# The experts' second bias moved from a TensorE product to VectorE, and the next tile's expert number read mid-tile

## Chip, cores and metric

One core of one Trainium2 chip runs the kernel. The metric is the device time of one execution in microseconds; the kernel before was timed three times, and once more under the profiler.

## What is computed

A vision tower: patches of 64 images are embedded (197 tokens of 192 numbers for each image, 12,608 in all), go through one attention layer, and then through a feed-forward layer with eight experts. Only the last one matters here. Cut to its core, with `xf` the normalised tokens:

```python
probs = softmax(xf @ switch_w + switch_b)
prob_max, routes = probs.max(-1), probs.argmax(-1)
...
keep = rank < capacity                     # by falling prob_max within each expert
h = gelu(einsum('ecd,edf->ecf', buf[:E], w1) + b1[:, None, :])
o = einsum('ecf,efd->ecd', h, w2) + b2[:, None, :]
y = where(keep[:, None], o[routes, dest_c], xf)
out = y * prob_max[:, None]                # and the result is h_in + out
```

`b2` is a row of 192 numbers for each expert. It is added to the second product of every token that its expert keeps, and so reaches the output times the token's probability.

## The kernel before

**Stages.** The image stage takes the first 1350 us or so: embedding, attention, routing and the writing of one record per token to DRAM, sorted by expert. A short planning stage follows: VectorE counts, in 23 bisection steps (line 1663 and those around 1723), the probability from which each expert is full, while the weights of the experts are loaded and each is split into a high and a low float16 half (ScalarE lines 1493 to 1495 make the high halves, GpSimd lines 1419 to 1423 the low ones; `weights`, `lows`). Then comes the tile stage, which this change is about: 57 tiles of 256 tokens, each of one expert.

**The order of the tile stage.** Every engine runs its own `step(s, p, r, q)` for s = 0 to 60 through `run_tiles`: eight steps written out, six rounds of a hardware loop with eight steps in its body (r = 0 to 7), and the rest written out. Semaphores tie the engines together. A tile passes through the steps like this, s being the tile's own number plus the offset:

- offset 0: SP reads the row number with `value_load` (line 1393) and loads the tile's records into `xr` (1395). VectorE normalises them into `xn4` (`normed`, line 1640, two instructions). ScalarE rounds them into the high half of `st4` (lines 1515 and 1516). VectorE makes the remainder (`remainder`, line 1648).
- offset 1: TensorE transposes `st4` (`turned`, line 1575, eight products), and ScalarE copies the result into `xt4` (line 1523).
- offset 2: TensorE reads the tile's expert number into a register with `value_load` (line 1587) and makes 30 products with the weights `w1s` of that expert into three PSUM banks (line 1597). ScalarE applies gelu to each bank (`gelu`, 1502, into `hf`) and rounds it (`high`, 1507, into `hh`). VectorE takes the low half of each third (`low`, 1766, into `hl`).
- offset 3: TensorE makes `y` in PSUM bank 7, for two halves t of 128 tokens. For each of them one product of `oneh` with the split bias `b2s` comes first (line 1609), then 18 products with `w2s` (line 1613). GpSimd works out `keepp` (1444 to 1459), the token's probability where it is kept. VectorE makes `base` (1791, two instructions), the part of the result that doesn't need `y`.
- offset 4: VectorE writes `orow = y * keepp + base` (line 1776, two instructions), and GpSimd sends it to the output by an indirect DMA (1465).

The order of one step on VectorE is therefore: `orow` of tile s-4, `xn4` of tile s, the first two thirds of `hl` of tile s-2, the remainder of tile s, the last third of `hl`, `base` of tile s-3. On ScalarE: gelu and rounding of the first third of tile s-2, `st4` of tile s, second third, `xt4` of tile s-1, last third. Both engines take their instructions strictly in this order. The waits that matter:

```python
act.wait_ge(S["xn4"], 2 * (s + 1))            # ScalarE, ahead of st4 of tile s
dve.wait_ge(S["hh"], 3 * (s - 2) + 1 + i)     # VectorE, ahead of low(i)
dve.wait_ge(S["based"], 2 * (s - 3))          # VectorE, ahead of orow
wait(pe, S["fin"], 2 * (s - 3))               # TensorE, ahead of y: bank 7 has been read
```

**Where the bias comes from.** SP loads `b2` into two partitions of `fb2`, which GpSimd has cleared; ScalarE rounds it into `b2s` (line 1490, ahead of its work for expert 2), GpSimd takes the low half (line 1429, behind its work for expert 2). `oneh` is a matrix of ones, so the product adds both halves to all 128 tokens.

## Time and profile before

| | |
|---|---|
| median of three runs | 1846.15 us (1843.81 to 1847.18) |
| the profiled execution | 1848.7 us |
| its span, first to last instruction | 1846.9 us |
| TensorE busy, share of the span | 89% |
| VectorE / ScalarE / GpSimd busy | 78% / 69% / 72% |
| granted TensorE clock, mean over the span | 0.954 of full |

The shares are means over three stages with different limits. The tile stage fills the last fifth or so of the span (about 1437 to 1847 us) and must be read by itself. TensorE's matmuls overlap each other in the profile: the duration of one is its latency, and what it costs is the distance from its start to that of the next.

### The profile page before, as it was taken

Reading aid. Unit: us, or ns where it says so; the run is one execution under the profiler, and the core shown is the slowest. Engines: PE = TensorE matmul, PEld = TensorE weight load, DVE = VectorE, ACT = ScalarE, POOL = GpSimd, SP = SyncE. Lnnn points to the kernel's source line nnn. Section 1 sums busy time; section 2 is a strip of 40 time slices with the busy share of each in tenths; the row PEclk is TensorE's granted clock in tenths of the full one; section 3 lists DMA queues with packets and bytes.
Section 4 is the critical chain, followed back from the end, with each engine's and each line's share of the span. In section 5 each row is a group of like instructions: output and inputs, shape, how many; then the busy total and the mean of one; then the engine's idle time right before and its main releaser. Section 6 shows DMA issues by size and latency. Waiting matters only on the chain. (4 is left out here: it accounts for less than half of the span.)

```text
span 1846.9 us, 64746 instructions
## 1 busy us (share of the span) xinstructions
PE 1646.8 (89%) x19512; PEld 1275.2 (69%) x19513; DVE 1446.5 (78%) x4036; ACT 1275.2 (69%) x2413; POOL 1328.1 (72%) x2410
## 2 busy tenths in 40 slices
PE   6789999999999999999999999998732999999998
PEld 5566766766667667667676676676422899999997
DVE  5578888888888888888888888888468566666665
ACT  2477777777777777777777777776422767677774
POOL 6557777777777787777777877775267467777776
PEclk9799999999999999999999999999755899999999
DMA  7122222222222222222222222221055121111110
GB/s 167 42 59 71 54 69 62 55 74 55 61 71 53 66 66 53 73 58 58 73 53 63 69 53 72 59 53 31 11 167 154 30 61 53 53 53 50 55 54 20
DMA packets 132649, 117.90 MB, mean 64 GB/s; under 512 B 11887, under 2 KB 126318, under 8 KB 132586
## 3 DMA queue, kind: packets, MB, share of 16 engines
q1 hardware_dynamic: 118665, 95.89, 21.1%
q0 software_dynamic: 11616, 19.61, 3.2%
q10 hardware_dynamic: 2304, 1.61, 0.3%
q8 instruction: 34, 0.56, 0.1%
q14 instruction: 30, 0.24, 0.0%
HBM read 86.01 MB, written 35.52 MB: 66 GB/s over the span
## 5 line engine op out<-in xcount | busy, mean ns | idle before, releaser
L1128 DVE TENSOR_REDUCE mx<-ps 128x4 f32<-128x788 f32 x384 | 374.6, 976 | 33.3 <-PE ps L873 20.0
L582 ACT ACTIVATE pt<-ps 128x788 f32<-128x788 f32 x384 | 318.4, 829 | 85.9 <-PE ps L793 85.5
L765 PE MATMUL ps<-wfs,xs 121*128 121x193 f16 x3072 | 307.3, 251 | 5.9 <-DVE xs L1022 3.3
L765 PEld LDWEIGHTS ps<-wfs,xs 121*128 121x128 f16 x3072 | 253.7, 99 | 37.1 <-issue 32.6
L1766 DVE TENSOR_TENSOR hl<-hf,hh 128x512 f16<-128x512 f32 x171 | 120.6, 705 | 138.8 <-ACT hh L1507 138.8
L1597 PE MATMUL ps<-xt,w1s 128*128 128x256 f16 x1710 | 198.4, 274 | 2.0 <-issue 1.9
L1465 POOL DMA_INDIRECT out_dram<-orow,xr x114 | 127.6, 1119 | 95.7 <-DVE orow L1776 66.8
L739 PE MATMUL ps<-wst,t 128*128 128x384 f16 (+1 forms) x1280 | 192.2, 289 | 3.7 <-DVE rb L1135 3.4
L808 PE MATMUL ps<-pt,va 128*32 128x197 f32 (+1 forms) x3072 | 170.2, 339 | 19.9 <-ACT pt L582 19.9
L793 PE MATMUL ps<-q2t,kms 64*128 64x197 f16 x1536 | 133.5, 250 | 57.3 <-ACT pt L582 54.2
L1613 PE MATMUL ps<-w2s,hh 128*128 x1368 | 181.1, 247 | 0.0
L1597 PEld LDWEIGHTS ps<-xt,w1s 128*128 x1710 | 164.7, 98 | 23.7 <-issue 3.6
L1502 ACT ACTIVATE hf<-ps 128x512 f32<-128x512 f32 x171 | 100.5, 588 | 108.3 <-PE ps L1597 108.3
L1613 PE MATMUL ps<-w2s,hl 128*128 x684 | 168.3, 246 | 0.0
L746 PE MATMUL ps<-idh,qks 128*128 128x128 f16 (+1 forms) x2304 | 165.5, 210 | 2.5 <-DVE hx L1108 1.4
L468 POOL DMA_INDIRECT records<-rec,idx x128 | 133.5, 1043 | 35.5 <-issue 32.3
L746 PEld LDWEIGHTS ps<-idh,qks 128*128 128x128 f16 (+1 forms) x2304 | 121.3, 98 | 48.9 <-issue 28.6
L793 PEld LDWEIGHTS ps<-q2t,kms 64*128 64x128 f16 x1536 | 48.3, 94 | 135.6 <-issue 77.2
L439 POOL TENSOR_TENSOR qks<-qk,qks 128x192 f16<-128x192 f32 x256 | 135.7, 550 | 7.9 <-ACT qks L612 7.9
L873 PE MATMUL ps<-kms,qt 64*128 64x197 f16 x1536 | 132.8, 251 | 6.6 <-DVE mx L1128 5.2
L1613 PEld LDWEIGHTS ps<-w2s,hh 128*128 128x128 f16 x1368 | 126.1, 97 | 9.8
L612 ACT ACTIVATE qks<-qk 128x384 f16<-128x384 f32 x128 | 66.4, 519 | 94.5 <-DVE qk L1145 94.5
(259 smaller groups left out, 4132.0 us busy)
## 6 DMA issues: line engine op xcount, KB each, us to landing
xb<-in_xt_dram SPq DMA_DIRECT2D x63, 741.1 KB
xr<-records SPq DMA_DIRECT2D x57, 196.0 KB, 2.4
hp<-hx SPq DMA_DIRECT2D x64, 96.0 KB
hr<-hp SPq DMA_DIRECT2D x64, 96.0 KB
f<-in_L_ffn_w_dram SPq DMA_DIRECT2D x8, 576.0 KB, 6.2
hp<-hx SPq DMA_DIRECT2D x64, 51.0 KB
hr<-hp SPq DMA_DIRECT2D x64, 51.0 KB
f<-in_L_ffn_w_dram SPq DMA_DIRECT2D x8, 384.0 KB, 3.7
```

The source lines that it names most:

```text
L439: pool.tensor_tensor(qks[:, 1 - p, t, HEADS * w:HEADS * (w + 1), 1 + w, :], src[:, w, :, :], hi[:, w, :, :], ALU.subtract).then_inc(S["qk_ ...
L468: pool.indirect_dma_start(records, bass.IndirectOffsetOnAxis(ap=idx[:, p, t:t + 1], axis=0), rec[:, p, t, :], None, bounds_check=EXPERTS * ...
L582: act.activation(pt[:, :, 2 * u:2 * u + 2, :].rearrange("p k c n -> p c k n"), ps[:, 2:4, 0:2 * TOK].rearrange("p c (k n) -> p c k n", k=2 ...
L739: last = pe.matmul(o, t1[:, q, a, t * P:(t + 1) * P], wst[:, w, c:c + n], start=(i == 0), stop=(i == 4))
L746: last = pe.transpose(half[:, i, t * P:t * P + n], qks[0:n, q, t, h:h + 2, :, :].rearrange("p h s r -> p (h s r)"), idh[0:n, 0:n])
L765: last = pe.matmul(ps[:, 6, t * 256:t * 256 + D + 1], xs[:, a, k, t * P:(t + 1) * P], wfs[:, w, k, :], start=(k == 0 and j == 0), stop=(k ...
L793: last = pe.matmul(ps[:, 2 + i, kt * TOK:(kt + 1) * TOK], kms[r, 1 - p, u, kt * P:(kt + 1) * P], q2t[r, u, 0:TOK], start=True, stop=True)
L808: last = pe.matmul(ps[32 * i:32 * i + 32, 5, 0:TOK], va[0:n, 1 - p, kt, 4 * g + i, :], pt[0:n, kt, 4 * g + i, :], start=(kt == 0), stop=(k ...
L873: last = pe.matmul(ps[:, i, q * TOK:(q + 1) * TOK], qt[r, u, q * P:(q + 1) * P], kms[r, p, u, 0:TOK], start=True, stop=True)
L1128: dve.tensor_reduce(mx[:, :, 2 * u:2 * u + 2].rearrange("p q i -> p i q"), ps[:, 0:2, 0:2 * TOK].rearrange("p i (q n) -> p i q n", q=2), A ...
L1597: last = pe.matmul(ps[:, 1 + 3 * p + f // 2, (f % 2) * PT:(f % 2 + 1) * PT], w1s[:, bass.ds(e, 1), w * FF + f * P:w * FF + (f + 1) * P], x ...
L1613: last = pe.matmul(y, a[:, 1 - p, at:at + P], w2s[:, bass.ds(e, 1), (2 * f + w) * D:(2 * f + w + 1) * D], start=False, stop=(f == FT - 1 a ...
```

## The change

- TensorE no longer makes the two bias products of a tile; the first product with `w2s` starts the accumulation. `b2s` is gone, and with it ScalarE's and GpSimd's instructions that made it and GpSimd's clearing of `fb2`.
- `fb2` is now filled in all 128 partitions by one broadcast DMA, which SP issues behind the weights of the last expert and ahead of the loads of the tiles. VectorE waits for it once, ahead of its first step.
- VectorE, behind the two `base` instructions of a step, reads the expert number of tile s-3 with a `value_load` and adds `fb2[expert] * keepp` to `base`, in two further instructions, each behind a wait for the first one of its half. The wait ahead of `orow` asks for four increments a tile.
- TensorE reads the expert number of the next tile behind the fourth of the six groups of five products (f = 3), except in the last step of a round of the loop (r = 7), behind which it is read at the step's start as before.

```diff
--- before.py
+++ after.py
@@ -209,7 +209,6 @@
         fb2 = sb("fb2", [P, EXPERTS, D])
         w1s = sb("w1s", [P, EXPERTS, 4 * FF], F16)
         w2s = sb("w2s", [P, EXPERTS, FT * 2 * D], F16)
-        b2s = sb("b2s", [P, EXPERTS, D], F16)
 
         xn4 = sb("xn4", [P, 4, 2, D])
         st4 = sb("st4", [P, 2, 2, 2, 256], F16)
@@ -1373,10 +1372,8 @@
             weights(1)
             sp.wait_ge(S["plan"], PLAN["b1_lo"])
             sp.dma_start(bflat.rearrange("s (p n) -> p s n", p=P), b1s[:, :, :]).then_inc(S["b1_out"], 16)
-            sp.wait_ge(S["f_zero"], 3)
-            for r in (0, 32):
-                sp.dma_start(fb2[r:r + 1, :, :], b2.rearrange("(a e) d -> a e d", a=1)).then_inc(S["b2_in"], 16)
             sp.wait_ge(S["b1_out"], 16)
+            sp.wait_ge(S["f_zero"], 2)
             for i, r in enumerate((64, 96)):
                 sp.dma_start(w1s[r:r + 1, :, 3 * FF:4 * FF], bflat[i:i + 1, :].rearrange("a (e n) -> a e n", e=EXPERTS)).then_inc(S["b1_back"], 16)
             sp.wait_ge(S["padrec"], 1)
@@ -1384,6 +1381,7 @@
                 sp.dma_start(records[DUMMY + t * P:DUMMY + (t + 1) * P, :], padrec[:, :]).then_inc(S["pad_out"], 16)
             for e in range(2, EXPERTS):
                 weights(e)
+            sp.dma_start(fb2[:, :, :].rearrange("p e d -> p (e d)"), b2.rearrange("e d -> (e d)").partition_broadcast(P)).then_inc(S["b2_in"], 16)
             sp.wait_ge(S["tail_out"], 32 * EXPERTS)
             sp.wait_ge(S["pad_out"], 32)
             sp.wait_ge(S["plan"], PLAN["rows"])
@@ -1401,10 +1399,9 @@
         def _(pool):
             early_done(pool)
             pool.memset(padrec[:, :], 0.0).then_inc(S["f_zero"], 1)
-            pool.memset(fb2[:, :, :], 0.0).then_inc(S["f_zero"], 1)
+            pool.wait_ge(S["f_zero"], 1)
+            pool.memset(w1s[64:P, :, 3 * FF:4 * FF], 0.0).then_inc(S["f_zero"], 1)
             pool.wait_ge(S["f_zero"], 2)
-            pool.memset(w1s[64:P, :, 3 * FF:4 * FF], 0.0).then_inc(S["f_zero"], 1)
-            pool.wait_ge(S["f_zero"], 3)
             pool.memset(st4[:, :, :, :, :], 0.0).then_inc(S["st4_zero"], 1)
             pool.wait_ge(S["st4_zero"], 1)
             pool.memset(st4[:, :, :, 0, D:256:32].rearrange("p a t c -> p (a t) c"), 1.0).then_inc(S["st4"], 1)
@@ -1422,13 +1419,7 @@
                 pool.wait_ge(S["f_lo"], 3 * e + 2)
                 pool.tensor_tensor(hi2[:, :, 1, :], f2[:, q, :, :], hi2[:, :, 0, :], ALU.subtract).then_inc(S["f_lo"], 1)
             pool.wait_ge(S["padrec"], 1)
-            for e in range(3):
-                lows(e)
-            pool.wait_ge(S["b2_hi"], 1)
-            pool.wait_ge(S["f_lo"], 9)
-            pool.tensor_tensor(b2s[32:64, :, :], fb2[32:64, :, :], b2s[32:64, :, :], ALU.subtract).then_inc(S["b2_lo"], 1)
-            pool.wait_ge(S["b2_lo"], 1)
-            for e in range(3, EXPERTS):
+            for e in range(EXPERTS):
                 lows(e)
             pool.wait_ge(S["plan"], PLAN["tables"])
 
@@ -1486,8 +1477,6 @@
                         end = act.value_load(tails[0:1, n:n + 1], min_val=0, max_val=DUMMY - PT)
                         for t in range(2):
                             act.dma_start(records[bass.ds(end + t * P, P), :], padrec[:, :]).then_inc(S["tail_out"], 16)
-                    act.wait_ge(S["b2_in"], 32)
-                    act.activation(b2s[:, :, :], fb2[:, :, :], ACT.Copy).then_inc(S["b2_hi"], 1)
                 act.wait_ge(S[f"f_in{q}"], 64 * (e // 2 + 1))
                 hi1, hi2 = w1s[:, e, :], w2s[:, e, :].rearrange("p (f s d) -> p f s d", f=FT, s=2)
                 act.activation(hi1[:, 0:FF], f1[:, q, 0, :], ACT.Copy).then_inc(S["f_hi"], 1)
@@ -1581,7 +1570,6 @@
             pe.wait_ge(S["f_hi"], 3 * EXPERTS)
             pe.wait_ge(S["f_lo"], 3 * EXPERTS)
             pe.wait_ge(S["b1_back"], 32)
-            pe.wait_ge(S["b2_lo"], 1)
 
             def step(s, p, r, q):
                 load = lambda n: pe.value_load(expt[0:1, bass.ds(n, 1)], min_val=0, max_val=EXPERTS - 1)
@@ -1589,7 +1577,7 @@
                 if within(s, 1) and not (isinstance(s, int) and s == 1):
                     turned(s, p)
                 if within(s, 2):
-                    e = expert["last"] = load(s - 2)
+                    e = expert["last"] = expert["next"] if r != 0 and "next" in expert else load(s - 2)
                     pe.wait_ge(S["xt4"], s - 1)
                     wait(pe, S["hf"], 3 * (s - 3))
                     for f in range(FT):
@@ -1599,6 +1587,8 @@
                                              start=(i == 0), stop=(i == 4))
                         if f % 2 == 1:
                             last.then_inc(S["h_ps"], 1)
+                        if f == FT // 2 and r != 7 and within(s, 1):
+                            expert["next"] = load(s - 1)
                 if within(s, 3):
                     e = expert["before"]
                     pe.wait_ge(S["hh"], 3 * (s - 2))
@@ -1606,12 +1596,11 @@
                     wait(pe, S["fin"], 2 * (s - 3))
                     for t in range(2):
                         y = ps[:, 7, t * D:(t + 1) * D]
-                        pe.matmul(y, oneh[:, :], b2s[:, bass.ds(e, 1), :], start=True, stop=False)
                         for f in range(FT):
                             at = f * PT + t * P
                             for i, (a, w) in enumerate(((hh, 0), (hh, 1), (hl, 0))):
                                 last = pe.matmul(y, a[:, 1 - p, at:at + P], w2s[:, bass.ds(e, 1), (2 * f + w) * D:(2 * f + w + 1) * D],
-                                                 start=False, stop=(f == FT - 1 and i == 2))
+                                                 start=(f == 0 and i == 0), stop=(f == FT - 1 and i == 2))
                     last.then_inc(S["y_ps"], 1)
             run_tiles(pe, step)
 
@@ -1757,6 +1746,7 @@
             remainder(1, 1)
             dve.wait_ge(S["sums"], SUMS["table"])
             dve.tensor_copy(tct[:, :, :], table[:, 2:4, :]).then_inc(S["plan"], 1)
+            dve.wait_ge(S["b2_in"], 16)
 
             def step(s, p, r, q):
                 def low(i):
@@ -1767,7 +1757,7 @@
 
                 ahead = isinstance(s, int) and s < 2
                 if within(s, 4):
-                    dve.wait_ge(S["based"], 2 * (s - 3))
+                    dve.wait_ge(S["based"], 4 * (s - 3))
                     dve.wait_ge(S["y_ps"], s - 3)
 
                     if not isinstance(s, int) or s >= 6:
@@ -1789,6 +1779,12 @@
                     dve.wait_ge(S["kept"], 9 * (s - 3) + 9)
                     for t in range(2):
                         dve.scalar_tensor_tensor(out=base[:, (r + 1) % 4, t, :], in0=xn4[:, (r + 1) % 4, t, :], scalar=keepp[:, (r + 1) % 4, 1, t:t + 1], in1=x[:, t, 0:D],
+                                                 op0=ALU.mult, op1=ALU.add).then_inc(S["based"], 1)
+                    e = dve.value_load(expt[0:1, bass.ds(s - 3, 1)], min_val=0, max_val=EXPERTS - 1)
+                    for t in range(2):
+                        dve.wait_ge(S["based"], 4 * (s - 3) + 1 + t)
+                        dve.scalar_tensor_tensor(out=base[:, (r + 1) % 4, t, :], in0=fb2[:, bass.ds(e, 1), :].rearrange("p e d -> p (e d)"),
+                                                 scalar=keepp[:, (r + 1) % 4, 0, t:t + 1], in1=base[:, (r + 1) % 4, t, :],
                                                  op0=ALU.mult, op1=ALU.add).then_inc(S["based"], 1)
             run_tiles(dve, step)
```

**VectorE, one step inside the loop body, from the base of tile s-3 to the normalising of the next tile.** `base`, `orow`, `xn`, `hl` are the tiles named above; ISA and REGISTER_ALU are work of the engine's sequencer. Before:

```order
L1791 SCALAR_TENSOR_TENSOR base<-xn,keepp,xr 128x192 [waits kept]
L1791 SCALAR_TENSOR_TENSOR base<-xn,keepp,xr 128x192
L1776 SCALAR_TENSOR_TENSOR orow<-ps,keepp,base 128x192 [waits y_out1,y_ps,based]
L1776 SCALAR_TENSOR_TENSOR orow<-ps,keepp,base 128x192
L1640 TENSOR_SCALAR xn<-xr 128x192 [waits x_lo,x_hi,x4_in7]
L1640 TENSOR_SCALAR xn<-xr 128x192
```

The same place in the changed kernel (its lines are 10 lower here):

```order
L1781 SCALAR_TENSOR_TENSOR base<-xn,keepp,xr 128x192 [waits kept]
L1781 SCALAR_TENSOR_TENSOR base<-xn,keepp,xr 128x192
L1783 REGISTER_ALU
L1783 TENSOR_LOAD expt
L1783 ISA x2
L1785 REGISTER_ALU
L1786 ISA [waits based]
L1786 SCALAR_TENSOR_TENSOR base<-fb,keepp,base 128x192
L1785 REGISTER_ALU
L1786 SCALAR_TENSOR_TENSOR base<-fb,keepp,base 128x192 [waits based]
L1760 REGISTER_ALU
L1766 SCALAR_TENSOR_TENSOR orow<-ps,keepp,base 128x192 [waits y_out6,y_ps,based]
```

A load of the expert number and two instructions now stand between `base` and `orow`; `orow` and the normalising of the next tile stay behind them.

**TensorE, the start of a tile's 30 products inside the loop body.** Before:

```order
L1575 MATMUL ps<-idh,st 128x128 [waits xt4,x_hi]
L1575 MATMUL ps<-idh,st 128x128 x7
L1587 ISA
L1587 TENSOR_LOAD expt
L1587 ISA x2
L1597 ISA [waits hf,xt4]
L1597 MATMUL ps<-xt,w1s 128x256
```

In the changed kernel the load stands in the middle of the products of the tile ahead:

```order
L1585 ISA
L1585 MATMUL ps<-xt,w1s 128x256
L1575 ISA
L1575 TENSOR_LOAD expt
L1575 ISA x2
L1585 ISA
L1585 MATMUL ps<-xt,w1s 128x256
L1585 ISA
L1585 MATMUL ps<-xt,w1s 128x256 x2
```

The load moved from between the transposes and the products to behind the 20th of the 30 products.

## Rows read from the trace of the kernel before

**Rows 1.** Busy time by stage: us, busy (x count) per engine, PEclk, DMA share, GB/s
```profile
100.00:1280.00 1180.00, 1104.82 (x14094) 801.48 (x14095) 1029.22 (x3006) 898.00 (x1749) 900.31 (x1614) 1.00 0.24 61
1443.00:1830.00 387.00, 384.12 (x4199) 351.61 (x4200) 251.82 (x550) 275.74 (x498) 273.06 (x594) 1.00 0.18 51
```
**Rows 2.** Timeline of TensorE, one tile: start us, us, engine, line, operation, count
```profile
1598.32 0.61 PE L1575 MATMUL ps<-idh,st 128*128 128x128 f16 x8
1598.77 3.44 PE L1597 MATMUL ps<-xt,w1s 128*128 128x256 f16 x30
1602.04 0.25 PE L1609 MATMUL ps<-b2s,oneh 128*128 x1
1602.12 0.33 PE L1613 MATMUL ps<-w2s,hh 128*128 x2
```
**Rows 3.** Who waited for whom, 1450 to 1840 us: total us, times, longest
```profile
DVE hl L1766 <- ACT hh L1507: 130.3, 166, 1.4
ACT hf L1502 <- PE ps L1597: 104.7, 55, 2.5
```
**Rows 4.** Timeline of VectorE in step 30, from last third to last third
```profile
1632.74 0.73 DVE L1766 TENSOR_TENSOR hl<-hf,hh 128x512 f16<-128x512 f32 x1 [0.85 <-ACT hh L1507]
...
1634.92 0.66 DVE L1640 TENSOR_SCALAR xn<-xr 128x192 f32<-128x192 f32 x2
...
1639.61 0.72 DVE L1766 TENSOR_TENSOR hl<-hf,hh 128x512 f16<-128x512 f32 x1 [0.90 <-ACT hh L1507]
```
**Rows 5.** Timeline of ScalarE in the same step, first and last link
```profile
1635.66 0.51 ACT L1515 ACTIVATE st<-xn 128x384 f16<-128x384 f32 x1
...
1638.94 0.63 ACT L1507 ACTIVATE hh<-hf 128x512 f16<-128x512 f32 x1
```
**Rows 6.** Timeline of VectorE in an ordinary step
```profile
1598.20 0.69 DVE L1766 TENSOR_TENSOR hl<-hf,hh 128x512 f16<-128x512 f32 x1 [0.90 <-ACT hh L1507]
1598.82 0.73 DVE L1791 SCALAR_TENSOR_TENSOR base<-xn,keepp,xr 128x192 f32<-128x192 f32 x2
1599.59 0.74 DVE L1776 SCALAR_TENSOR_TENSOR orow<-ps,keepp,base 128x192 f32<-128x192 f32 x2
1600.25 0.66 DVE L1640 TENSOR_SCALAR xn<-xr 128x192 f32<-128x192 f32 x2
```
**Rows 7.** VectorE's last third in step 3, and in step 56
```profile
1451.05 0.69 DVE L1766 TENSOR_TENSOR hl<-hf,hh 128x512 f16<-128x512 f32 x1 [0.90 <-ACT hh L1507]
...
1820.90 0.73 DVE L1766 TENSOR_TENSOR hl<-hf,hh 128x512 f16<-128x512 f32 x1 [0.90 <-ACT hh L1507]
```
**Rows 8.** The line of TensorE's load, 1597 to 1599 us: ns min/median/max, starts
```profile
L1587 PEldq TENSOR_LOAD <-expt x1: 300/300/300, 1597.7 to 1597.7; - x1
L1587 PEldq SEQ_ASSERT  x1: 18/18/18, 1598.3 to 1598.3; - x1
```
**Rows 9.** Groups by line: busy us, mean ns of one, idle us before, releaser
```profile
L1791 DVE SCALAR_TENSOR_TENSOR base<-xn,keepp,xr 128x192 f32<-128x192 f32 x114 | 42.3, 410 | 0.6 <-POOL keepp L1459 0.6
```
**Rows 10.** ScalarE's loads of such a register (line 1486)
```profile
L1486 ACTq TENSOR_LOAD <-tails x8: 290/395/632, 1364.7 to 1377.2; - x8
```
**Rows 11.** Planning stage, timelines of ScalarE and GpSimd: the making of b2s
```profile
1379.08 1.48 ACT L1490 ACTIVATE b2s<-fb 128x1536 f16<-128x1536 f32 x1 [11.90 <-issue]
...
1389.10 3.08 POOL L1429 TENSOR_TENSOR b2s<-fb,b2s 32x1536 f16<-32x1536 f32 x1
```
**Rows 12.** End of the planning stage, timelines of VectorE and GpSimd
```profile
1426.01 3.11 DVE L1735 TENSOR_TENSOR_SCAN tied<-onef,scr 128x788 f32<-128x788 f32 x1
1429.05 2.64 DVE L1640 TENSOR_SCALAR xn<-xr 128x192 f32<-128x192 f32 x2
...
1427.55 3.74 POOL L1423 TENSOR_TENSOR w2s<-f,w2s 128x1152 f16<-128x1152 f32 x1
```
**Rows 13.** DMA: the expert's second weights (page), and SP's first tile loads
```profile
f<-in_L_ffn_w_dram SPq DMA_DIRECT2D x8, 576.0 KB, 6.2
...
L1395 SPq DMA_DIRECT2D xr<-records x8: 372/373/397, 1416.8 to 1424.8; - x8
```

## The prediction

> **What bounds the kernel now.** The change touches only the tile stage and the planning stage ahead of it, so I read those by themselves. First the busy times by stage: between 1443 and 1830 us TensorE is busy for 384 of 387 us at the full granted clock (1.00, the 2.4 GHz level), VectorE for 252, ScalarE for 276, GpSimd for 273 [rows 1]. By that view TensorE is the bound and VectorE has a third of its time free. TensorE's timeline agrees: transposes, 30 products and the products of y follow each other without a gap, 8 x 0.056 + 30 x 0.109 + 38 x 0.083 = 6.85 us a tile [rows 2].
>
> Second, who waited for whom: the waits of the stage are ScalarE's gelu for TensorE (1.9 us a tile) and VectorE's `hl` for ScalarE (2.3 us a tile in three pieces) [rows 3]. Idle time of that size looks like room for more work on VectorE. It is room only if it lies where the work is put, so the third view is the order of one step on VectorE and ScalarE together [rows 4, 5]. There is a ring in it. VectorE's last third of `hl` (1632.74) is followed by `base`, `orow`, and the normalising of the next tile, done at 1634.92 + 0.66 = 1635.58. ScalarE's `st4` needs that and starts at 1635.66; behind it, in order, stand gelu and rounding of the second third, the copy of `xt4`, and gelu and rounding of the last third, which ends at 1639.57. VectorE's next last third needs that and starts at 1639.61. The ring closes in one step: 2.84 + 0.08 + 3.95 = 6.87 us, and in this step nothing in it waits for TensorE. In an ordinary step the VectorE part is 1600.25 + 0.66 - 1598.20 = 2.71 us [rows 6], so the ring needs 2.71 + 0.08 + 3.95 = 6.74 us; I take 6.75. It runs 53 times between step 3 and step 56, in 1820.90 - 1451.05 = 369.85 us, which is 6.98 us a step [rows 7].
>
> So two limits lie close together: TensorE, 6.85 us plus what the ends of the loop's rounds cost it, and the ring, 6.75 us. VectorE's idle time lies elsewhere, between the thirds of `hl`.
>
> **What the change removes from TensorE.** Two products a tile, each 0.083 us from start to start (1602.04 to 1602.12, rounded) [rows 2]: 0.166 us a tile, so that its own limit falls to about 6.69 us, or 57 x 0.166 = 9.5 us in all. That is the most the removed products can give.
>
> **The load in the middle of the products.** Today the load's work in TensorE's sequencer lasts from 1597.7 (the load, 0.30 us) to 1598.3 (its check), and with the address worked out ahead of it I estimate 0.75 us [rows 8]. It runs while products of y and transposes are under way, and the 30 products follow the transposes without a gap [rows 2]. It is hidden now, and the two loads at the start of a round stay where they are. Moving it is worth nothing where it was hidden. If the sequencer is less than 0.75 us ahead at the new place it can cost up to that much a tile, but TensorE will have 7.5 - 6.7 = 0.8 us a tile free by the sum below. I take 0. Without that cover the bounds are 0 and 57 x 0.4 = 23 us (half of the load not covered).
>
> **What the change adds to VectorE.** Two instructions of the form of `base` (scalar times tensor plus tensor, 128 x 192, float32, all in SBUF). They stand inside the ring, between `base` and `orow`. One takes 0.41 us and a pair 0.73 us, so that they start 0.73 - 0.41 = 0.32 us apart where nothing is waited for; call it 0.33. `orow`, which waits for the second one (started at 1598.82 + 0.32 = 1599.14), starts at 1599.59, 0.45 us behind it [rows 6, 9]. If the new pair flows at 0.33 us it adds 0.66 us; if each one waits out its predecessor it adds 2 x 0.45 = 0.90 us. The load ahead of it takes the sequencer some 0.75 us on TensorE [rows 8]; the load alone took 0.29 to 0.63 us on ScalarE [rows 10]. VectorE's sequencer has pushed `base` soon after the last third starts (an estimate: 0.3 us in, since `base` waits for nothing that is late), so the load is through some 1.05 us in and the wait and the address a further 0.2 to 0.3 us; the earliest start of the new pair is 0.62 + 0.33 + 0.33 = 1.28 us in. That is a near thing, and I take 0.78 us, the middle of the two ends.
>
> **The sum of the tile stage.** The ring grows to 6.75 + 0.78 = 7.53 us and becomes the limit, TensorE's 6.69 us being well below it. 53 x 7.53 = 399.1 us against 369.85: **+29.2 us**. With 6.74 + 0.66 it is +22.4, with 6.86 + 0.90 it is +41.4.
>
> **The planning stage.** ScalarE loses 1.48 us ahead of expert 2 and GpSimd 3.08 us behind it [rows 11]. Loads of later experts wait for those halves, so GpSimd should be done some 4 us earlier than 1427.55 + 3.74 = 1431.29 [rows 12]. VectorE's scan ends at 1429.12; the two normalisings behind it take 2.64 us where the same pair takes 0.66 us elsewhere, and end with GpSimd's last instruction [rows 6, 12]. With GpSimd out of the way I take **-2.0 us**, the bounds being 0 and -2.0, since the scan itself hangs on VectorE's own counting. The broadcast of `b2` is 128 x 6144 bytes = 768 KB; 576 KB land in 6.2 us, so 8.3 us in proportion [rows 13]. SP issues it behind the last weights, near 1416.8 where its tile loads begin now; VectorE asks for it behind its first two tiles' normalising, which begins at 1429.05 [rows 12, 13]. I cost it at nothing, the cover being 12 us less 8.3; without cover it costs up to about 4 us once. The last three tiles' y, behind the ring, is shorter by 0.5 us at most; I take **-0.2 us**.
>
> **Total**: 29.2 - 2.0 - 0.2 = +27.0 us. The profiled execution took 1848.7 us (span 1846.9), so 1875.7 on its scale; the median of the runs shown is 2.55 us lower, so the forecast is 1846.15 + 27.0 = **1873.2 us**.
>
> **The rule that reads it otherwise.** [rows 1] alone show TensorE at 99% and VectorE at 65% of the stage. The Trainium skill, Perfetto Trace Analysis, "Identifying the Most-Contended Engine", says to take the engine with the highest occupancy (for TensorE the share of weight loads) as the bottleneck and to optimise it first. By that rule this change takes work from the right engine and the time falls by 9.5 us; by the rows of the ring it rises. The same page, "Optimization Strategy", asks what a gap waits for, and that is the view I go by. I give the first rule's outcome a chance of its own:
>
> **Rival 1, TensorE stays the bound: faster.** If the ring had slack that I don't see (say, if ScalarE's `st4` could wait without pushing what is behind it), the two products count in full: -9.5 - 2.0 = -11.5 us, 1834.7 us. For it speaks that in most steps the ring waits 0.2 to 0.3 us for TensorE's gelu input; against it that the smallest distance from `xn4` to `st4` is 0.08 us, so that 0.7 us more doesn't fit. It decides at an addition of 6.98 - 6.75 = 0.23 us to the ring: below that the change gains. The pair alone is three times that. Chance 0.09.
>
> **Rival 2, VectorE's load is not hidden: slower still.** If the load begins only when the second `base` is done (0.41 us behind its start), or VectorE's sequencer is slower by as much, the new pair starts 0.41 + 0.75 = 1.16 us behind that start, and `orow` 1.16 + 0.33 + 0.45 = 1.94 us behind it where it is 0.45 now: 1.49 us a step. 53 x 8.24 = 436.7, +66.9 - 2.2 = +64.7 us, 1910.8 us. Against it: TensorE's load runs beside its products [rows 8]. Chance 0.09.
>
> **Rival 3, the two sides cancel**, by a partly absorbed pair (0.23 us a step): within 0.2%. Chance 0.02. A clock that falls because TensorE idles 11% of the time I count within the forecast's tail: in the image stage it was busy 94% and had the full clock throughout [rows 1].
>
> **The numbers.** Forecast 0.80, all of it slower; rivals 0.09, 0.09, 0.02. A measurement of this kernel can tell 0.2% (3.7 us) from no change: faster 0.09, same 0.02, slower 0.89. The forecast's own ends are 1846.15 + 22.4 - 2.2 = 1866 and 1846.15 + 41.4 = 1888. The range takes in a ring that is a little shorter than read and a load that is partly late: 1859 to 1900 us; rivals 1 and 2 lie outside.
>
> **What the profile after would show.** Right: ScalarE now waits for `xn4` ahead of `st4` in every step; the distance between last thirds is about 7.5 us; TensorE has gaps of 0.8 us a tile, ahead of y (waiting for `orow`) or ahead of the transposes; the first normalising takes 0.66 us. Wrong: last thirds 6.8 us apart and TensorE without gaps (rival 1), or the new pair starting over a microsecond behind the second `base` (rival 2). If TensorE stops in the middle of the 30 products for longer than its free 0.8 us, the moved load is what I mis-costed.

## The result, and the profile after

The changed kernel takes 1867.59 us (median of four runs, 1865.68 to 1871.90) beside 1846.66 us of the kernel before (four runs, 1843.81 to 1848.55): a ratio of 1.0112 with a 95% interval of 1.0097 to 1.0128. It is slower, by 20.9 us between the medians, where 27.0 us were forecast. The profiled execution took 1867.33 us, with a span of 1865.5 us against 1846.9 us. Where do these 18.6 us lie? The image stage ends 1.0 us later, the planning stage (from its first instruction on VectorE to the first product with `w1s`) takes 82.9 us instead of 87.3, and the tile stage behind that takes 432.0 us instead of 409.9: +1.0 - 4.4 + 22.1, with the rounding.

Busy times by stage of the kernel after, with the columns of [rows 1]:

```profile
1443.00:1845.00 402.00, 385.98 (x4022) 324.39 (x4022) 277.56 (x648) 276.81 (x490) 266.24 (x584) 1.00 0.17 49
```

TensorE is busy for 386 of 402 us, 96%, where it was 384 of 387 [rows 1]. VectorE is busy for 278 of 402 us, 69%, so by this view it still has nearly a third of its time free. The granted clock is at its full level in both.

The waits of the kernel after, 1450 to 1858 us (us in total, times, longest):

```profile
DVE hl L1756 <- ACT hh L1496: 121.8, 111, 1.4
POOL out_dram L1456 <- DVE orow L1766: 97.4, 53, 12.5
ACT hf L1491 <- PE ps L1585: 69.7, 54, 1.8
ACT st L1504 <- DVE xn L1629: 49.9, 52, 1.3
PEld ps L1585 <- issue: 24.3, 46, 0.7
```

The fourth row is the new one. ScalarE's `st4` now waits for VectorE's normalising in 52 steps, 0.96 us each in the mean. Its wait for TensorE (third row) has shrunk from 104.7 to 69.7 us [rows 3]. The ring read in [rows 4, 5] has closed in every step from s = 5 on. Here is one, first on VectorE, from the last third of `hl` of one step to that of the next:

```profile
1602.66 0.73 DVE L1756 TENSOR_TENSOR hl<-hf,hh 128x512 f16<-128x512 f32 x1 [0.90 <-ACT hh L1496]
1603.31 0.74 DVE L1781 SCALAR_TENSOR_TENSOR base<-xn,keepp,xr 128x192 f32<-128x192 f32 x2
1603.97 0.74 DVE L1786 SCALAR_TENSOR_TENSOR base<-fb,keepp,base 128x192 f32<-128x192 f32 x2
1604.74 0.74 DVE L1766 SCALAR_TENSOR_TENSOR orow<-ps,keepp,base 128x192 f32<-128x192 f32 x2
1605.40 0.66 DVE L1629 TENSOR_SCALAR xn<-xr 128x192 f32<-128x192 f32 x2
...
1610.06 0.72 DVE L1756 TENSOR_TENSOR hl<-hf,hh 128x512 f16<-128x512 f32 x1 [0.90 <-ACT hh L1496]
```

and on ScalarE:

```profile
1606.10 0.52 ACT L1504 ACTIVATE st<-xn 128x384 f16<-128x384 f32 x1 [0.53 <-DVE xn L1629]
...
1609.40 0.63 ACT L1496 ACTIVATE hh<-hf 128x512 f16<-128x512 f32 x1
```

From 1602.66 the normalising is done at 1605.40 + 0.66 = 1606.06, `st4` starts at 1606.10, ScalarE's last rounding ends at 1610.03, and the next last third starts at 1610.06: 3.40 + 0.04 + 3.96 = 7.40 us. Against [rows 6] one distance on VectorE has grown: from the second `base` (1603.31 + 0.33) to `orow` it is 1.10 us, where it was 0.45. The new pair adds 0.65 us. (From the last third to `base` it is 0.65 us here and 0.62 in that row, as in other steps of both kernels.) The 53 steps from step 3 to step 56 take 393.50 us (1446.71 to 1840.21) against 369.85 [rows 7], +23.65 us.

The load of the register is hidden. In VectorE's sequencer (ns min/median/max, first and last start):

```profile
L1783 DVEq TENSOR_LOAD <-expt x57: 299/305/550, 1446.7 to 1855.7; - x57
L1783 DVEq FUSED_REGOPS  x57: 190/190/210, 1447.3 to 1856.0; - x57
```

It takes 0.3 us, and the address 0.2 us, but the new pair starts 1603.97 - 1602.66 = 1.31 us into the ring, directly behind the second `base`.

### The profile page after: what moved, and what is told of

Its sections match the earlier page's. It is cut to its first block and busy times, and to the rows that moved or that the text cites. A ratio compares the mean times of both kernels' runs of the same rounds, so it can differ in the third digit from the quotient of the medians.

```text
span 1865.5 us, 64991 instructions
## 1 busy us (share of the span) xinstructions
PE 1655.0 (89%) x19398; PEld 1254.2 (67%) x19399; DVE 1475.0 (79%) x4151; ACT 1279.6 (69%) x2412; POOL 1319.2 (71%) x2408
## 5 line engine op out<-in xcount | busy, mean ns | idle before, releaser
L1585 PE MATMUL ps<-xt,w1s 128*128 128x256 f16 x1710 | 205.0, 274 | 12.6 <-issue 12.6
L1585 PEld LDWEIGHTS ps<-xt,w1s 128*128 x1710 | 159.5, 98 | 46.5 <-issue 25.0
```

Of the source, the lines that this page charges most:

```text
L1585: last = pe.matmul(ps[:, 1 + 3 * p + f // 2, (f % 2) * PT:(f % 2 + 1) * PT], w1s[:, bass.ds(e, 1), w * FF + f * P:w * FF + (f + 1) * P], x ...
```

## Experiments

Eleven kernels were run. Each is timed against the kernel before on the same chip (its medians there were 1846.34, 1846.74 and 1847.12 us). "53 steps" is the same measure as above: 369.85 us before, 393.50 us after.

| kernel | median us | ratio to before (95%) | planning us | 53 steps us |
|---|---|---|---|---|
| before | 1846.66 | 1 | 87.3 | 369.85 |
| after | 1867.59 | 1.0112 (1.0097 to 1.0128) | 82.9 | 393.50 |
| e1_load_back | 1867.42 | 1.0108 (1.0092 to 1.0125) | 84.6 | 393.53 |
| e2_load_moved_only | 1851.49 | 1.0034 (1.0021 to 1.0048) | 84.2 | 374.29 |
| e3_no_dve_load | 1868.49 | 1.0120 (1.0105 to 1.0136) | 82.7 | 393.52 |
| e4_pair_twice | 1902.79 | 1.0312 (1.0295 to 1.0329) | 82.8 | 428.4 |
| e5_both_out | 1840.12 | 0.9959 (0.9946 to 0.9972) | 82.6 | 367.23 |
| e6_both_out_load_back | 1835.53 | 0.9939 (0.9925 to 0.9954) | 82.4 | 362.93 |
| e7_before_base_out | 1846.54 | 0.9991 (0.9981 to 1.0002) | 85.3 | 369.26 |
| e8_no_bias_products | 1840.17 | 0.9964 (0.9951 to 0.9977) | 88.5 | 363.3 |
| e9_before_pool_waits | 1844.97 | 0.9988 (0.9979 to 0.9996) | 84.4 | 369.78 |
| e10_best_pool_waits | 1833.96 | 0.9933 (0.9918 to 0.9947) | 81.4 | 362.87 |
| e11_best_late_load | 1837.14 | 0.9945 (0.9931 to 0.9959) | 82.2 | 364.27 |

**Is it the pair, or its load?** e3_no_dve_load takes VectorE's register load out of the changed kernel. It leaves out the choice of the expert: every tile gets the second bias of expert 0.

```diff
-                    e = dve.value_load(expt[0:1, bass.ds(s - 3, 1)], min_val=0, max_val=EXPERTS - 1)
                     for t in range(2):
                         dve.wait_ge(S["based"], 4 * (s - 3) + 1 + t)
-                        dve.scalar_tensor_tensor(out=base[:, (r + 1) % 4, t, :], in0=fb2[:, bass.ds(e, 1), :].rearrange("p e d -> p (e d)"),
+                        dve.scalar_tensor_tensor(out=base[:, (r + 1) % 4, t, :], in0=fb2[:, 0, :],
```

> The changed kernel without VectorE's load of the expert number: the bias is always that of expert 0, so the output lacks the right bias for the other experts. Theory: the load is over before the second base has started, the pair already runs at 0.33 us from start to start, so 1867.6 us within 2. Rival (the load holds the pair up): up to 0.4 us a step less, down to 1846.

Its 53 steps take 393.52 us, the same to 0.02 us. The load costs nothing, and neither does an address taken from a register. e4_pair_twice doubles the suspected cost: a second pair with the same inputs, into a tile that nothing reads.

```diff
+                    for t in range(2):
+                        dve.wait_ge(S["based"], 6 * (s - 3) + 3 + t)
+                        dve.scalar_tensor_tensor(out=twice[:, t, :], in0=fb2[:, bass.ds(e, 1), :].rearrange("p e d -> p (e d)"),
+                                                 scalar=keepp[:, (r + 1) % 4, 0, t:t + 1], in1=base[:, (r + 1) % 4, t, :],
+                                                 op0=ALU.mult, op1=ALU.add).then_inc(S["based"], 1)
```

> The changed kernel with the pair of bias instructions made a second time into a scratch tile, at the same place in the ring. Theory: 0.66 us more in each of 53 steps, +35 us, 1902.6 us (1899 to 1908). Rival (TensorE bounds, and what VectorE does is absorbed): under +10 us.

The 53 steps take 428.4 us, +34.9 us or 0.66 us a step. The timeline of VectorE shows why:

```profile
1606.36 0.73 DVE L1757 TENSOR_TENSOR hl<-hf,hh 128x512 f16<-128x512 f32 x1 [0.90 <-ACT hh L1497]
1607.01 0.73 DVE L1782 SCALAR_TENSOR_TENSOR base<-xn,keepp,xr 128x192 f32<-128x192 f32 x2
1607.67 0.73 DVE L1787 SCALAR_TENSOR_TENSOR base<-fb,keepp,base 128x192 f32<-128x192 f32 x2
1608.33 0.73 DVE L1792 SCALAR_TENSOR_TENSOR twice<-fb,keepp,base 128x192 f32<-128x192 f32 x2
```

Each pair begins 0.66 us behind the one ahead of it. What stands in the ring costs its own length, 53 times, and nothing absorbs it.

**The same work outside the ring.** If the place is the cause and not the work, the change must gain when its instructions move to where VectorE idles. e5_both_out keeps every instruction of the changed kernel and writes a step in another order: `base` between the first and the second third of `hl`, the load and the bias pair between the remainder and the last third.

```diff
                     low(0)
-                    low(1)
-                if within(s, 0) and not ahead:
-                    remainder(s, p, r)
-                if within(s, 2):
-                    low(2)
                 if within(s, 3):
...
                         dve.scalar_tensor_tensor(out=base[:, (r + 1) % 4, t, :], in0=xn4[:, (r + 1) % 4, t, :], scalar=keepp[:, (r + 1) % 4, 1, t:t + 1], in1=x[:, t, 0:D],
                                                  op0=ALU.mult, op1=ALU.add).then_inc(S["based"], 1)
+                if within(s, 2):
+                    low(1)
+                if within(s, 0) and not ahead:
+                    remainder(s, p, r)
+                if within(s, 3):
                     e = dve.value_load(expt[0:1, bass.ds(s - 3, 1)], min_val=0, max_val=EXPERTS - 1)
...
                                                  op0=ALU.mult, op1=ALU.add).then_inc(S["based"], 1)
+                if within(s, 2):
+                    low(2)
```

e6_both_out_load_back is e5 with TensorE's load at the start of the tile, as before. e1_load_back has the same edit in the changed kernel alone:

```diff
-                    e = expert["last"] = expert["next"] if r != 0 and "next" in expert else load(s - 2)
+                    e = expert["last"] = load(s - 2)
...
-                        if f == FT // 2 and r != 7 and within(s, 1):
-                            expert["next"] = load(s - 1)
```

> The changed kernel with base moved between the first and second third of hl and the bias pair behind the remainder, both out of the ring, into idle stretches of VectorE; the same work on every engine. Theory: the ring falls to 7.40 - 0.66 - 0.66 = 6.1 us and TensorE bounds again, at 6.69 us and what the rounds' ends cost if its moved load is hidden: about 1833 us; if the moved load costs it 0.4 us a tile, about 1853. Rival (VectorE simply has too much work): stays above 1860.

> As the one before, with TensorE's load back at the start of a tile. Theory: TensorE bounds at 6.69 us and the rounds' ends: 1846.7 - 9.5 - about 3 of the planning stage = 1834 us. The distance to the kernel before this one is the price of the moved load where TensorE bounds. Rival (the removed products gain nothing): 1846.

> The changed kernel with TensorE's load of the expert number back at the start of a tile. Theory (the ring VectorE - ScalarE - VectorE bounds the tile stage at 7.40 us a step): TensorE has time to spare, so the time stays at that of the changed kernel, 1867.6 us within 3, and last thirds of hl stay 7.4 us apart. Rival (the load in the middle of the 30 products is what costs): the time falls by at least 10 us, towards 1850.

e5 is 27 us faster than the changed kernel with the same instructions, and faster than before. Its 1840 us lie between the two times it was given, 1833 with a hidden load and 1853 with 0.4 us a tile. e6 gains 4.3 us more in the 53 steps. In e1 the same edit moves them by 0.03 us: under the ring, where TensorE has time to spare, the place of its load makes no difference to the time. A step of e6 on VectorE:

```profile
1602.10 0.69 DVE L1754 TENSOR_TENSOR hl<-hf,hh 128x512 f16<-128x512 f32 x1 [1.05 <-ACT hh L1496]
1602.71 0.74 DVE L1774 SCALAR_TENSOR_TENSOR base<-xn,keepp,xr 128x192 f32<-128x192 f32 x2
1603.86 0.69 DVE L1754 TENSOR_TENSOR hl<-hf,hh 128x512 f16<-128x512 f32 x1 [0.41 <-ACT hh L1496]
1604.47 0.55 DVE L1635 TENSOR_TENSOR st<-xn,st 128x384 f16<-128x384 f32 x1
1605.04 0.75 DVE L1784 SCALAR_TENSOR_TENSOR base<-fb,keepp,base 128x192 f32<-128x192 f32 x2
1605.92 0.73 DVE L1754 TENSOR_TENSOR hl<-hf,hh 128x512 f16<-128x512 f32 x1
1606.58 0.73 DVE L1764 SCALAR_TENSOR_TENSOR orow<-ps,keepp,base 128x192 f32<-128x192 f32 x2
1607.23 0.65 DVE L1627 TENSOR_SCALAR xn<-xr 128x192 f32<-128x192 f32 x2
```

`orow` follows the last third at once. The two pairs fill what was idle time, the last third isn't late by them, and TensorE is the bound again (windows, and the first waits, which no longer hold ScalarE's wait for `xn4`):

```profile
1443.00:1820.00 377.00, 375.20 (x4073) 334.36 (x4072) 283.73 (x655) 274.38 (x495) 289.70 (x595) 1.00 0.19 52
```

```profile
ACT hf L1491 <- PE ps L1585: 97.3, 55, 2.4
DVE hl L1754 <- ACT hh L1496: 83.6, 113, 1.7
```

**What bounded the kernel before?** e7_before_base_out moves `base` out of the ring of the kernel before (the same edit, with nothing else to move), which frees 0.66 us of it. e8_no_bias_products is the kernel before with the line `pe.matmul(y, oneh[:, :], b2s[:, bass.ds(e, 1), :], start=True, stop=False)` gone and nothing in its place (the first product with `w2s` starts the accumulation): it leaves out the second bias.

> The kernel before with base moved out of the ring in the same way, nothing else. Theory: TensorE bounds in most steps and the ring in a few (the smallest slack is 0.08 us), so little is gained: 1842 to 1846. Rival (the ring bounds before as well): 53 x 0.2 = -10 us, 1836.

> The kernel before without the two bias products on TensorE, and with no bias on VectorE either: the output lacks the second bias; b2s is still made. TensorE's limit falls by 0.166 us a tile. Theory: the ring at 6.75 to 6.85 us becomes the limit in many steps, so 5 to 9 us are gained: 1838 to 1842. Rival (TensorE alone bounds): the full 9.5 us, 1837.

With the ring shorter the 53 steps stay within 0.6 us (369.26), and the median of 1846.54 us lies a little above the range given. With fewer products they fall by 6.6 us (363.3). So the kernel before was bound by TensorE, with the ring close below it. e8 also sizes the gain that the change was in reach of: e6, which does compute the bias, takes 362.93 us, as little as the kernel that leaves it out. No run moves the pair alone and leaves `base` in the ring. e8 is the nearest to it: its ring holds `base` and no pair, and it comes within 0.4 us of e6, so the moved `base` is worth little here.

**The moved load.** e2_load_moved_only puts TensorE's load into the middle of the products in the kernel before (the two pieces of e1's diff, reversed).

> The kernel before with only TensorE's load moved into the middle of the products; the bias is still a product. My prediction took this at 0 because the load was hidden where it stood: 1846.7 us within 2. The trace of the changed kernel speaks for a cost that the ring hides there: the first half of y follows the products at some 0.11 us a product instead of 0.083, about 0.3 to 0.5 us a tile, which with TensorE as the bound would be 57 x 0.4 = +23 us, less what the ring's closeness already costs: 1850 to 1870.

It costs 4.4 us in the 53 steps, which is not 0.4 us a tile as I had expected from the worst case, but not nothing either. It lies in one tile a round. Of the eight distances in a round from the first product with `w1s` of one tile to that of the next, the second grew from 7.08 to 7.85 us and the others stayed within some hundredths. TensorE's timeline shows that tile:

```profile
1589.69 2.37 PE L1597 MATMUL ps<-xt,w1s 128*128 128x256 f16 x20 [0.35 <-issue]
1592.49 1.32 PE L1597 MATMUL ps<-xt,w1s 128*128 128x256 f16 x10 [0.42 <-issue]
```

TensorE stops for 0.42 us behind the 20th of the 30 products, exactly where the load was put, and waits for nothing but its sequencer. In the kernel before the same tile had no stop inside its products. In the other tiles of this kernel the load is covered. I take it that behind a round's start, with its branch and its own two loads, the sequencer is not ahead of the engine; the run shows the place and the size, not this reason. e11_best_late_load tried a third place in the fastest version: the load that the first tile of a round needs for its y goes behind the products instead of ahead of them.

```diff
-                expert["before"] = load(s - 3) if r == 0 and within(s, 3) else expert.get("last")
...
-                    e = expert["before"]
+                    e = load(s - 3) if r == 0 else expert["before"]
```

> As the one before; at the start of each round of the loop TensorE loads the expert number of tile s-3 behind the 30 products instead of ahead of the transposes, so that not both loads stand in a row. Expected: the step at the start of a round falls by up to 0.4 us, 1 to 3 us over six rounds. Rival: what is saved ahead of the products is lost at the first half of y: within 1 us.

1837.14 us against 1833.96, and 1.4 us more in the 53 steps: a miss. The step at the start of a round falls by some 0.5 us, as hoped (7.32 to 6.82 us from last third to last third, for example), but the one behind it grows by 0.7 (6.77 to 7.52). The intervals of the two ratios overlap, so only the steps say it.

**The planning stage.** It became 4.4 us shorter, more than the 2.0 forecast, and the forecast reason isn't there. The gain is at its beginning. In the kernel before, four short instructions of VectorE:

```profile
1362.80 1.60 DVE L1685 TENSOR_TENSOR start<-end,ntile 128x1 f32<-128x1 f32 x1
1364.44 1.74 DVE L1687 TENSOR_SCALAR ended<-c,end 128x128 f32<-128x128 f32 x1
...
1366.22 2.46 DVE L1691 SCALAR_TENSOR_TENSOR sel<-c,start,ended 128x128 f32<-128x128 f32 x1
1368.72 1.53 DVE L1694 SCALAR_TENSOR_TENSOR vals<-c,vrow,sel 128x57 f32<-128x57 f32 x1
```

and GpSimd beside them:

```profile
1362.76 1.63 POOL L1419 TENSOR_TENSOR w1s<-f,w1s 128x768 f16<-128x768 f32 x1 [0.52 <-ACT w2s L1495]
1364.46 1.63 POOL L1421 TENSOR_TENSOR w1s<-f,w1s 64x768 f16<-64x768 f32 x1
1366.17 2.36 POOL L1423 TENSOR_TENSOR w2s<-f,w2s 128x1152 f16<-128x1152 f32 x1
1368.49 1.68 POOL L1419 TENSOR_TENSOR w1s<-f,w1s 128x768 f16<-128x768 f32 x1
```

Each of VectorE's ends when one of GpSimd's does (1364.40 and 1364.39, 1366.18 and 1366.09, 1368.68 and 1368.53, 1370.25 and 1370.17). In the kernel after:

```profile
1363.48 0.15 DVE L1674 TENSOR_TENSOR start<-end,ntile 128x1 f32<-128x1 f32 x1
1363.66 0.35 DVE L1676 TENSOR_SCALAR ended<-c,end 128x128 f32<-128x128 f32 x1
1364.05 0.35 DVE L1680 SCALAR_TENSOR_TENSOR sel<-c,start,ended 128x128 f32<-128x128 f32 x1
1364.43 0.28 DVE L1683 SCALAR_TENSOR_TENSOR vals<-c,vrow,sel 128x57 f32<-128x57 f32 x1
```

```profile
1364.72 1.65 POOL L1416 TENSOR_TENSOR w1s<-f,w1s 128x768 f16<-128x768 f32 x1 [2.79 <-ACT w2s L1484]
```

GpSimd's first low half began 0.01 us behind the end of the last of them, and the four took 1.2 us from start to end instead of 7.5. At the end of the stage it went the other way, and VectorE met GpSimd more often than before:

```profile
1419.58 2.68 DVE L1722 TENSOR_SCALAR scr<-pe_e,lo 128x788 f32<-128x788 f32 x1
1422.30 1.80 DVE L1724 TENSOR_TENSOR_SCAN tied<-onef,scr 128x788 f32<-128x788 f32 x1
1424.02 3.34 DVE L1629 TENSOR_SCALAR xn<-xr 128x192 f32<-128x192 f32 x2
```

The first normalising takes 3.34 us, where it took 2.64 [rows 12] and I had expected 0.66. Is the overlap the cause at the beginning? e9_before_pool_waits makes GpSimd in the kernel before wait until VectorE has made `vals`:

```diff
             pool.wait_ge(S["padrec"], 1)
+            pool.wait_ge(S["plan"], PLAN["vals"])
```

> The kernel before with one wait more: GpSimd begins its first low half only when VectorE has made vals. Theory (GpSimd's long instructions hold VectorE's short ones with two SBUF inputs at that place, which cost the kernel before some 5 us in its planning stage and none or little in the changed one): the four instructions start, ended, sel and vals take 0.15 to 0.35 us each, the planning stage falls from 87.3 us to 82 to 84, the tile stage stays at 369.9 us for 53 steps. Rival (chance in when the weights land): the planning stage stays within its spread of 84 to 88.

The four take 0.15, 0.34, 0.35 and 0.28 us again, and the planning stage 84.4 us instead of 87.3. The whole is 2 us faster (0.9979 to 0.9996). The 6 us at the beginning don't come through in full. The first normalising gains 2.0 us more (0.64 us), but the scan takes 3.84 us where it took 3.11 [rows 12], and the second normalising, 0.66 us long in the kernel before, is now the one that meets GpSimd's last low half:

```profile
1427.16 4.12 DVE L1641 TENSOR_SCALAR xn<-xr 128x192 f32<-128x192 f32 x2
```

VectorE gets there earlier in the stage and finds GpSimd still at work. 84.4 us is just outside the 82 to 84 given. The tile stage stayed as it was, as expected.

e10_best_pool_waits is e6 with this wait, and with one more that holds GpSimd's halves of the last expert until VectorE's first tile is normalised:

```diff
             for e in range(EXPERTS):
+                if e == EXPERTS - 1:
+                    pool.wait_ge(S["xn4"], 2)
                 lows(e)
```

> The fastest kernel so far (base and bias pair out of the ring, load at the tile's start) with two waits for GpSimd: ahead of its first low half as in the one before, and ahead of the last expert's low halves for the first tile's xn4. Theory: the first normalising takes 0.66 us instead of 3.3, and the planning stage falls by 1 to 2.5 us: 1833 to 1835. Rival (GpSimd's delayed work then holds what follows, or TensorE waits for it): no change or slower.

At 1833.96 us it has the lowest median of all, 13 us below the kernel before, with a planning stage of 81.4 us. Against e6 (1835.53 us) the intervals overlap; that the second wait gains isn't shown.

What decides whether GpSimd's first half falls on the four isn't settled. It starts when the first weights have arrived and ScalarE has rounded them, 13.1 us behind the stage's first instruction in the kernel before and 14.1 in the kernel after, but 13.25 in e1 and 15.4 in e3, whose code there is the same as after's. The four were all clean in after, e3, e4 and e5; in e1, e2 and e6 one of them was held, in e7 two, in e8 three. So of the 4.4 us, a part may be how the arrivals fell in that execution and not the change.

## Why the prediction was right, and where it was not

**The ring as the new bound: shown.** The forecast named a ring through VectorE and ScalarE in which nothing waits for TensorE, 6.75 us long, that would pass TensorE's limit once the pair stood in it. It is 7.40 us, `st4` waits for `xn4` in 52 steps, and the tests of its cause agree: the pair doubled costs its length again (e4), with the pair and `base` moved out it costs nothing (e5, e6), and a shorter ring gives 0.6 us in the kernel before (e7), where it did not bind.

**One link of the ring: misread.** The forecast took it that in the step of [rows 4, 5] nothing waits for TensorE. ScalarE's instructions ahead of `st4` in that step of the kernel before say otherwise:

```profile
1634.49 0.60 ACT L1502 ACTIVATE hf<-ps 128x512 f32<-128x512 f32 x1 [1.78 <-PE ps L1597]
1635.12 0.63 ACT L1507 ACTIVATE hh<-hf 128x512 f16<-128x512 f32 x1
```

`st4` starts at 1635.66 [rows 5], 0.54 us behind the rounding. In the ordinary step it does so too (1600.69 and 1601.23), although `xn4` had been done for 0.32 us there. So `st4` followed ScalarE's own order, behind a gelu that had waited for TensorE, and most of the 0.08 us was slack: where `st4` does wait for `xn4` it starts 0.03 to 0.04 us behind it. The length came out right all the same, because VectorE's part is 0.03 us longer than [rows 6] has it when the ring binds. That the two cancel is luck. The length itself is confirmed by e8, whose ring has no pair: where `st4` starts 0.03 us behind `xn4` there, last thirds are 6.73 us apart (1456.21 to 1462.94). TensorE's sum in the forecast comes to 6.87 us and not 6.85; nothing hangs on it.

**The pair's 0.78 us: mis-sized.** I took the middle between 0.66 (the pair flows) and 0.90 (each instruction waits out its predecessor), and it took 0.65. The ring without it was right, 7.40 - 0.65 = 6.75. Over 53 steps that is 53 x 0.13 = 6.9 us; steps a little longer than 7.40 us at the ends of rounds gave 1.3 of it back, so that 393.5 us came where 399.1 were forecast. What happened is the forecast's lower end, a pair that flows. Between the profiled executions the distance from +27.0 to +18.6 is 8.4 us: 5.6 from this term, 2.4 from the planning stage, 1.3 from the tile stage outside the 53 steps, less 1.0 that the image stage ended late. `base` flows at 0.33 us [rows 6, 9] and the new pair did the same, as each of its instructions waits for the `base` of its own half, two back, and not for the one directly ahead. I had the dependence in the diff and did not let it decide between the ends.

**VectorE's load, hidden: right** (rival 2 falls, e3). The nearness that I saw in it was overstated. The pair starts 1.31 us into the ring against an earliest 1.28 by the sum, and this is where the flow of the two pairs puts it anyway.

**TensorE's moved load at 0: the price was right under the ring, "hidden" was not.** In the changed kernel TensorE stops at the load in six of the eight tiles of a round. An ordinary tile, with the load's place behind the 20th product:

```profile
1617.24 2.35 PE L1585 MATMUL ps<-xt,w1s 128*128 128x256 f16 x20
1619.84 1.28 PE L1585 MATMUL ps<-xt,w1s 128*128 128x256 f16 x10 [0.25 <-issue]
```

At 0.109 us a product the 21st would start at 1617.24 + 20 x 0.109 = 1619.42; it starts 0.42 us later. Over the 53 steps such delays behind the 20th product add up to 16 us. In e1 TensorE stops ahead of the products instead, where the load stands there:

```profile
1605.28 3.46 PE L1585 MATMUL ps<-xt,w1s 128*128 128x256 f16 x30 [0.39 <-issue]
```

Neither stop costs time, since the ring binds and TensorE has 7.40 - 6.69 = 0.7 us a tile free; this is the cover that the forecast counted on. Where TensorE is the bound the load does cost 4.4 us (e2, and 4.3 in e5 against e6), in one tile of a round, and the ordinary tiles show no stop. So whether TensorE's sequencer is ahead depends on the kernel around it: it was in the ordinary tiles of e2, and not behind a round's start, nor in most tiles of the changed kernel. Why is not shown.

**The removed products.** 0.166 us a tile, 8.8 us in 53 steps, were forecast as the most that they can give. e8 got 6.6 us, 0.12 a tile: in its steps the smallest distance from `xn4` to `st4` is 0.03 us, so in some of them the ring was the limit. But the ring did not keep the rest: in e6, where that distance is never under 0.79 us, 6.9 us were gained. Where the other 2 us are is open.

**The planning stage at -2.0: right in sign, wrong in its step.** "GpSimd out of the way" of the first normalising did not happen. GpSimd was done 79.0 us into the stage against 81.7 before, 2.6 us earlier and not 4; ahead of the last expert ScalarE still waited 3.75 us for the weights to land. VectorE came to the first normalising 6.0 us earlier in the stage (73.4 us against 79.4), which the forecast had left out, so GpSimd was in its way for longer. What was gained lies at the other end of the stage, in four instructions that I had not looked at.

**The rule of the contended engine.** TensorE was at 99% and VectorE at 65%, and work went from the first to the second; the tile stage became 22 us longer. The Trainium skill, Perfetto Trace Analysis, "Identifying the Most-Contended Engine", read as the prediction reads it, would have had this change gain. The traces here side with its other section, "Optimization Strategy", which goes from a gap to the instruction that it waits for. Yet the first rule isn't idle: with the pair and `base` outside the ring (e6) moving the same work gains 6.9 us in the 53 steps.

**TensorE's gaps.** I had looked for 0.8 us a tile in one piece, ahead of y or of the transposes. The windows show 16 us idle in 402, some 0.3 us a tile, and the waits put most of it to "issue" ahead of products with `w1s`: that is the stop at the moved load, in the middle of the 30 products, and not ahead of y or of the transposes. The rest of TensorE's free time lies in smaller delays, such as 0.22 us instead of 0.11 from the last of the 30 products to the first of y. This does not touch the sum, but whoever looks for a bound by the share of busy time would still find TensorE at 96%.

**The b2 broadcast, hidden: right.** It was issued at 1414.1 us and landed 7.6 us later; VectorE's first use is at 1448.0.

## What to carry to other kernels

Idle time of an engine is room only in the place where it lies: with in-order engines, draw the ring of instructions that closes from one step to the next across all engines, and put new work between the parts of it where an engine waits, not between those where the others wait for it. The same instructions made this kernel 21 us slower behind the last third and, with `base` ahead of it as well and TensorE's load left where it was, 11 us faster ahead of it (6.9 us of that in the 53 steps, most of the rest in the planning stage). A change that takes work from the bound should be tried with its replacement in at least two places before it is dropped.

## What the hardware showed that was not expected

An instruction of VectorE on 128 x 1 elements takes 0.15 us alone and 1.60 us when GpSimd's `tensor_tensor` started 0.04 us ahead of it; it ends with GpSimd's. Holding GpSimd back (e9) gives the 0.15 us again. A count over 788 elements isn't touched. In e9, VectorE and GpSimd side by side:

```profile
1365.20 1.03 DVE L1669 TENSOR_SCALAR_CACHE_REDUCE scr<-pe_e,c 128x788 f32<-128x788 f32 x1
```

```profile
1364.78 1.64 POOL L1419 TENSOR_TENSOR w1s<-f,w1s 128x768 f16<-128x768 f32 x1 [2.52 <-ACT w2s L1496]
```

1.03 us is what it takes with GpSimd idle as well. The Trainium skill, GPSIMD Engine Reference, "Specifications", says that the two engines share their SBUF interface and contend where VectorE has two inputs in SBUF or runs in a two-port mode. The traces agree for `start`, which has two such inputs (0.15 against 1.60 us).

A register load in the middle of TensorE's products costs 0.8 us in one tile of a round (7.85 us between tiles instead of 7.08, e2) and nothing that can be seen in the seven others. In the changed kernel, where the ring binds and TensorE has time free, the same load stops it for some 0.4 us in ordinary tiles too; with the load back at the tile's start (e1) the time is the same.
